# Level 1's SiLU cross attention, from a loop of separate stages over four batch elements to one unrolled pipeline

## What was changed

The loop and its stages give way to one function, `silu_cross`, that writes all four elements out as one list of events in order of a nominal time; each engine walks the list and does its own. Preparation of the next element and the finish of the one before are set between the attention's steps. A step is now two heads: two score matmuls from the two halves of the partitions, one SiLU over 1024 columns, one product with the mask over 1024 columns. Every fourth product is GpSimd's, as are the norms; the mask is multiplied in place, in a ring of five. The stacks are filled by DMAs from SBUF to SBUF, 64 of 64 KB for an element, in place of the matmuls with `repeats`. The projection of V is 256 columns wide in place of 512. In `window_ffn` one of GpSimd's two rotary products of a tile goes to VectorE, and two small loads are issued ahead of a large one.

```diff
...
                         pool.wait_ge(scaled, g + 1)
...
-                        for z in range(2):
-                            tab = tab_c[:, i, z, :].unsqueeze(1).to_broadcast([P, H, DH])
-                            nc.gpsimd.tensor_tensor(heads(roped[:, i % 2, :])[:, z], heads(unit[:, i % 2, :])[:, z],
-                                                    tab, ALU.mult).then_inc(straightened, 1)
+                        tab = tab_c[:, i, 0, :].unsqueeze(1).to_broadcast([P, H, DH])
+                        nc.gpsimd.tensor_tensor(heads(roped[:, i % 2, :])[:, 0], heads(unit[:, i % 2, :])[:, 0],
+                                                tab, ALU.mult).then_inc(straightened, 1)
...
@@ -2085,6 +2084,10 @@
                         dve.wait_ge(tables_done, 2 * (n // B + 1))
                         if g:
                             dve.wait_ge(roped_done, g)
+                        if g >= 2:
+                            dve.wait_ge(filled, filled_by("tr", (g - 2) // NT, 2 * ((g - 2) % NT) + 1))
+                        nc.vector.tensor_tensor(heads(roped[:, i % 2, :])[:, 1], heads(unit[:, i % 2, :])[:, 1],
+                                                tab_c[:, i, 1, :].unsqueeze(1).to_broadcast([P, H, DH]), ALU.mult)
                         for lo in (0, R):
                             ins = nc.vector.tensor_tensor(heads(rot[:])[:, :, :, lo:lo + R],
                                                           heads(unit[:, i % 2, :])[:, :, :, R - lo:DH - lo],
@@ -2093,7 +2096,7 @@
                         ins.then_inc(crossed, 1)
                     elif kind == "rope":
                         g = NT * n + i
-                        dve.wait_ge(straightened, 2 * (g + 1))
+                        dve.wait_ge(straightened, g + 1)
                         dve.wait_ge(crossed, g + 1)
                         nc.vector.tensor_tensor(roped[:, i % 2, :], roped[:, i % 2, :], rot[:], ALU.add)\
                             .then_inc(roped_done, 1)
...
+def silu_cross(nc, A, C, ident, X_all, Y_all, ctx_all, logits, zeros, zeroed):
+    STEPS, GROUPS, RING, O_RING, M_RING = 32, 4, 5, 2, 2
+    STEP = 1.6
+    PERIOD = STEP * STEPS
...
+        for i in range(STEPS):
+            put(STEP * i, "score", m, i)
+            put(STEP * i + 0.4, "silu", m, i)
+            put(STEP * i + 1.5, "mask_pool" if i % 4 == 2 else "mask_dve", m, i)
+            if i % 2:
+                put(STEP * (i + 2) + 0.3, "weigh", m, i // 2)
+        for g in range(GROUPS):
+            put(STEP * (8 * g + 10), "take", m, g)
+        for t in range(NT):
+            at = PERIOD + 4.9 + 3.2 * t
+            put(at, "mix", m, t)
+            put(at + 2.0, "mix_add", m, t)
+            put(at + 2.4, "y_stats", m, t)
+            put(at + 3.4, "y_rows", m, t)
+            put(1.0 + 1.6 * t, "x_add", m + 1, t)
+            put(2.0 + 1.6 * t, "x_stats", m + 1, t)
+            put(3.0 + 1.6 * t, "x_rows", m + 1, t)
+            put((0.5, 0.6, 45.5, 48.7)[t], "mask_load", m + 1, t)
+            put(43.5 + 3.2 * t, "mask_set", m + 1, t)
+        for c in range(DC):
+            put(PERIOD + 22.7 + 0.5 * c, "yt", m, c)
+            put(PERIOD + 23.4 + 0.5 * c, "yt_copy", m, c)
+            put(14.5 + 0.5 * c, "xt", m + 1, c)
+            put(15.2 + 0.5 * c, "xt_copy", m + 1, c)
+            for x, at in ((1, 1.7 + 3.2 * c), (0, 17.7 + 3.2 * c)):
+                put(at, "qk", m + 1, 2 * (1 - x) + c)
+                put(at + 1.8, "high", m + 1, 2 * (1 - x) + c)
+                put(at + 2.5, "low", m + 1, 2 * (1 - x) + c)
+            put((9.7, 26.5)[c], "v", m + 1, c)
+            put((11.6, 28.4)[c], "v_copy", m + 1, c)
+        put(PERIOD + 26.0, "logit", m, 0)
+        put(PERIOD + 26.6, "logit_copy", m, 0)
+        put(7.5, "stack", m + 1, 1)
+        put(23.5, "stack", m + 1, 0)
+        return out
+    order = [event[1:] for event in sorted((e for m in range(-1, B + 1) for e in frame(m)), key=lambda e: e[0])]
...
+        wq, wk, wv = (sb(n, [P, DC, D]) for n in ("wq", "wk", "wv"))
...
+        HL = sb("HL", [P, 2, 2, DC, N], F32R)
+        stacks = [sb(f"stack{i}", [P, 2, 8, N], F32R) for i in range(2)]
+        V = [sb(f"V{i}", [P, NT, 512]) for i in range(2)]
+        mask_int = sb("mask_int", [P, 2, N], I32)
+        mask = sb("mask", [P, NT, N])
+        W = sb("W", [P, RING, 2 * BANK])
+        ONT = sb("ONT", [P, GROUPS, N])
+        SB = [es.enter_context(nc.psum_tensor(f"l1_S{i}", [P, 2 * BANK], F32)) for i in range(2)]
+        M = [es.enter_context(nc.psum_tensor(f"l1_M{i}", [P, BANK], F32)) for i in range(M_RING)]
+        O = [es.enter_context(nc.psum_tensor(f"l1_O{i}", [P, BANK], F32)) for i in range(O_RING)]
...
+            def masked(s):
+                n, i = s // STEPS, s % STEPS
+                if i % 4 == 2:
+                    return masked_pool, nth_mask["mask_pool"][(n, i)] + 1
+                return masked_dve, nth_mask["mask_dve"][(n, i)] + 1
+            def both_heads(s):
+                return W[:, s % RING, :].rearrange("p (r q) -> p r q", r=2)
+            def mask_of(i):
+                return mask[:, (i % 8) // 2, :].unsqueeze(1).to_broadcast([P, 2, N])
+            def stack_part(queue, n, x, part):
+                p, s, j = part // 8, part // 2 % 4, part % 2
+                low = s // 2 if x == 0 else s % 2
+                queue.dma_start(stacks[n % 2][64 * j + 16 * s:64 * j + 16 * (s + 1), x, p::4, :].bitcast(F32),
+                                HL[32 * p + 16 * j:32 * p + 16 * (j + 1), low, x, :, :].bitcast(F32))\
+                    .then_inc(stacked, 16)
+            @block.sync
+            def _(sp):
+                for dst, name in ((wk, "Wk"), (wv, "Wv"), (wq, "Wq"), (wo, "Wo")):
...
+                    elif kind == "stack":
+                        sp.wait_ge(dve_took, nth_dve[("low", n, 1 if i else 3)] + 1)
+                        if n >= 2:
+                            sp.wait_ge(scored, STEPS * (n - 1))
+                        for part in range(32 if n else 16):
+                            stack_part(sp, n, i, part)
...
+                def rstd_of(moments, t, x):
+                    done[0] += 1
+                    nc.gpsimd.tensor_scalar(var[:], moments[:, t, 1:2], EPS, 1.0, ALU.add, ALU.mult)\
+                        .then_inc(var_done, 1)
+                    pool.wait_ge(var_done, done[0])
+                    nc.gpsimd.tensor_tensor(rstd[:, x, t:t + 1], var[:], power[:], ALU.pow).then_inc(rstd_done, 1)
+                    pool.wait_ge(rstd_done, done[0])
+                for kind, n, i in order:
+                    g = NT * n + i
+                    if kind == "x_rows":
+                        pool.wait_ge(x_moments, g + 1)
+                        rstd_of(mv, i, 0)
+                        nc.gpsimd.tensor_scalar(tile(Y_all, n, i), tile(X_all, n, i), mv[:, i, 0:1], rstd[:, 0, i:i + 1],
+                                                ALU.subtract, ALU.mult).then_inc(x_normed, 1)
...
+                    elif kind == "mask_pool":
+                        s = STEPS * n + i
+                        pool.wait_ge(silu_done, s + 1)
+                        pool.wait_ge(masks_set, NT * n + (i % 8) // 2 + 1)
+                        nc.gpsimd.tensor_tensor(both_heads(s), both_heads(s), mask_of(i), ALU.mult)\
+                            .then_inc(masked_pool, 1)
+            @block.tensor
+            def _(pe):
+                pe.wait_ge(w_landed, 128)
...
+                    elif kind == "qk":
+                        q, c = i >= 2, i % 2
+                        if q:
+                            pe.wait_ge(act_took, nth_act[("xt_copy", n, DC - 1)] + 1)
+                        dst = claim(kind, n, i)
+                        for d in range(DC):
+                            ins = nc.tensor.matmul(dst[:], (wq if q else wk)[:, d, c * P:(c + 1) * P],
+                                                   XNT[:, d, :] if q else ctx_all[:, n, d * N:(d + 1) * N],
+                                                   start=(d == 0), stop=(d == DC - 1))
+                        ins.then_inc(filled, 1)
...
+                    elif kind == "score":
+                        s, p, kt = STEPS * n + i, 2 * (i // 8) + i % 2, (i % 8) // 2
+                        if i == 0:
+                            pe.wait_ge(stacked, 16 * 64 * (n + 1))
+                        if s >= 2:
+                            pe.wait_ge(silu_done, s - 1)
+                        for r in range(2):
+                            rs = slice(64 * r, 64 * r + 64)
+                            ins = nc.tensor.matmul(SB[s % 2][:, r * BANK:(r + 1) * BANK],
+                                                   stacks[n % 2][rs, 1, p, kt * P:(kt + 1) * P],
+                                                   stacks[n % 2][rs, 0, p, :], start=True, stop=True)
+                        ins.then_inc(scored, 1)
+                    elif kind == "weigh":
+                        last = STEPS * n + 2 * i + 1
```

(75 more changed lines are left out.)

169 lines of the change are left out of this document (added).

## The program it belongs to

```python
x = x + _L0_ffn_ref(_layernorm(x), ...)
x = x + _L1_xattn_ref(_layernorm(x), ctx, ctx, mask, ...)   # this one
x = x + _L1_ffn_ref(_layernorm(x), ...)                     # starts with logits = x_normed @ gate_W.T

def _L1_xattn_ref(query, key, value, mask, Wq, bq, Wk, bk, Wv, bv, Wo):   # 16 heads of 16
    q, k, v = split_heads(query @ Wq.T + bq), split_heads(key @ Wk.T + bk), split_heads(value @ Wv.T + bv)
    scores = einsum('bhqd,bhkd->bhqk', q, k) * 0.25
    scores = where(mask == 0, -1e9, scores)
    attn = silu(scores)                                      # 0 where masked
    return einsum('bhqk,bhkd->bhqd', attn, v).reshape(B, Sq, 256) @ Wo.T
```

## Where the time went without the edit

| what | us |
|---|---|
| median of 3 runs | 3623.61 (3621.66 to 3625.98) |
| the profiled execution's own time | 3621.89 |
| its span | 3620.1 |
| `window_ffn` ends | 1316 |
| first and last SiLU of level 1's attention start | 1374.9 and 1746.3 |
| the routing stage after it starts | 1776 |

### Profiler output for the unedited kernel

How to read it: one execution, slowest core, us unless ns; L and a number is a source line. 1 busy time by engine, 2 the same in 40 slices (tenths; PEclk the granted TensorE clock), 3 DMA queues, 4 the chain that set the end, 5 groups by cost and what they waited for, 6 DMA issues and landing times. The chain is left out here.

```text
span 3620.1 us, 57535 instructions
## 1 busy us (share of the span) xinstructions
PE 2964.3 (82%) x18176; PEld 2114.7 (58%) x18176; DVE 1928.9 (53%) x3537; ACT 1511.2 (42%) x2947; POOL 1732.8 (48%) x2051
## 2 busy tenths in 40 slices
PE   3888679998888867877599999989995899792994
PEld 1333255555555533333399999955564899451994
DVE  2666343444444316554677666645554566352664
ACT  0555333333333315554455555524443456110552
POOL 1010454445454300000099888855543888554786
PEclk7999889999999978877799999999997899896997
DMA  6222100000000010000266666520003788211884
GB/s 182 47 55 39 51 4 4 2 20 24 12 4 4 3 41 12 0 12 12 82 211 222 208 205 210 183 73 19 13 1 95 212 231 231 70 30 46 232 232 140
DMA packets 146399, 314.35 MB, mean 87 GB/s; under 512 B 18276, under 2 KB 84038, under 8 KB 145095
## 3 DMA queue, kind: packets, MB, share of 16 engines
q1 hardware_dynamic: 130886, 278.85, 25.8%
q0 software_dynamic: 9216, 25.18, 2.1%
q10 hardware_dynamic: 6144, 8.40, 1.3%
HBM read 246.31 MB, written 47.19 MB: 81 GB/s over the span
## 5 line engine op out<-in xcount | busy, mean ns | idle before, releaser
L931 POOL TENSOR_TENSOR exp_w_low<-exp_raw,exp_w_high 128x256 fp32r<-128x256 f32 x464 | 381.4, 823 | 572.0 <-ACT exp_w_high L1027 572.0
L937 POOL TENSOR_TENSOR exp_h_low<-exp_hidden,exp_h_high 128x256 fp32r<-128x256 f32 x464 | 504.1, 1087 | 144.8 <-DVE exp_hidden L1079 144.2
L976 PE MATMUL exp_H<-exp_x_high,exp_w_high 128*128 128x256 f32 x1856 | 532.6, 287 | 25.8 <-DVE exp_hidden L1079 14.7
L976 PE MATMUL exp_H<-exp_x_low,exp_w_high 128*128 128x256 f32 x1856 | 531.1, 286 | 0.0
L976 PE MATMUL exp_H<-exp_x_high,exp_w_low 128*128 128x256 f32 x1856 | 530.8, 286 | 0.0
L1027 ACT ACTIVATE exp_w_high<-exp_raw 128x768 fp32r<-128x768 f32 x464 | 388.6, 838 | 120.9 <-DMA exp_raw<-in_L_weights 120.9
L1071 DVE TENSOR_TENSOR exp_w_low<-exp_raw,exp_w_high 128x512 fp32r<-128x512 f32 x464 | 367.9, 794 | 70.6 <-ACT exp_w_high L1027 70.5
L976 PEld LDWEIGHTS exp_H<-exp_x_high,exp_w_high 128*128 128x128 f32 x1856 | 362.5, 195 | 27.9 <-issue 15.6
L1039 ACT ACTIVATE exp_gated<-exp_H 128x256 f32<-128x256 f32 x464 | 178.4, 384 | 474.5 <-PE exp_H L976 413.2
L1079 DVE TENSOR_TENSOR exp_h_high<-exp_gated,exp_H 128x256 fp32r<-128x256 f32 x464 | 194.4, 419 | 337.6 <-ACT exp_gated L1039 262.8
L976 PEld LDWEIGHTS exp_H<-exp_x_low,exp_w_high 128*128 128x128 f32 x1856 | 362.6, 195 | 0.0
(11 more groups left out here) (291 smaller groups left out, 6032.2 us busy)
## 6 DMA issues: line engine op xcount, KB each, us to landing
exp_raw<-in_L_weights SPq DMA_DIRECT2D x124, 768.0 KB, 4.5
exp_raw<-in_L_weights SPq DMA_DIRECT2D x216, 384.0 KB, 3.5
exp_X<-xs SPq DMA_DIRECT2D x85, 256.0 KB, 4.6
os<-const_sb SPq DMA_DIRECT2D x85, 256.0 KB, 4.2
cr_stack<-cr_HL SPq DMA_DIRECT2D x128, 64.0 KB, 2.6
cr_stack<-cr_HL ACTq DMA_DIRECT2D x128, 64.0 KB, 2.6
xs<-zeros SPq DMA_DIRECT2D x1, 5888.0 KB, 20.2
t_mask_int<-in_maskT SPq DMA_DIRECT2D x4, 1024.0 KB, 4.7
```

What stands on the lines that cost most here:

```text
L931: nc.gpsimd.tensor_tensor(w_low[u][:, f, W13:], raw[:, f, W13:], w_high[u][:, f, W13:], ALU.subtract).then_inc(w2_split, 1)
L937: nc.gpsimd.tensor_tensor(h_low[:, f, :], hidden[:, f % 2, :], h_high[:, f, :], ALU.subtract)\
L976: ins = nc.tensor.matmul(H[f % RING][:, a * TS:(a + 1) * TS], w[u][:, f, cols], x[u][:, c, :], start=(c == 0 and k == 0), stop=(c == DC - ...
```

## On the chip

Change in run time: -3.0%.

| | us |
|---|---|
| before, in the same comparison | 3622.64 |
| after | 3513.43 (3511.09 to 3516.01) |
| ratio | 0.9698, 95% interval 0.9681 to 0.9715 |
| span of the profiled execution after | 3509.8 |

The kernel is 3% faster, by 109 us, where 191 had been forecast; 3513 lies well outside the range of 3410 to 3466. `window_ffn` now ends at 1310 us and routing starts at 1666.5: the stretch took 464 us by the same marks before (the last instruction of `window_ffn` ended at 1312.5 us, 3.5 before the 1316 of the table) and takes 356.5 after, and `window_ffn` ends 2.5 us earlier.

A forecast was written before the change was run, and what follows sets the result against it. TensorE was to bound the attention at 55 us an element; preparation 43, periods between 205 and tail 20 made 268 us for 459, 191 less. Forecast 3433 us, between 3410 and 3466, chance of faster 0.97.

The forecast's parts named there:

- the stretch: Level 1's attention with its loads, from 1316 to 1775 us: 268 us forecast for 459, 191 less.
- the overlap of the stages: In the attention, the pipeline runs an element's 66 us of projections, norms and copies under the attention's steps.
- The four elements: Between preparation and tail: four periods less what prologue and tail already hold, 205 us.
- TensorE bounds it: In the attention's pipeline, TensorE is the fullest engine and sets the period, 55 us for an element.
- stretched: VectorE's 44 us of masks and small work for an element, said to lengthen where GpSimd works beside it.
- some 0.95 of full speed: Clock of a TensorE kept busy in the attention: 65 us at about 0.8 become 55 us.
- The first element's preparation: Ahead of the attention, left bare: loads, norms, projections, issue of the stacks, landing and gaps, 43 us.
- The tail: After the attention: output projection, norm and logits, 20 us.
- The rotary product moved to VectorE: In `window_ffn`, the rope product moved from GpSimd to VectorE roughly balances: no term.
- The rival of the prediction: In the attention, GpSimd's in-place masks hold the ring of five and slow VectorE: 3.5 us steps, 3635 us; slower, chance 0.02.

## Review

### Why the prediction was wrong

The direction was right, and so was the overlap of the stages; that TensorE then bounds the loop was not. The run of stages, in which 66 of an element's 111 us lay beside the attention, became one pipeline of 68 us for an element, and the kernel 109 us faster (ratio 0.9698, interval 0.9681 to 0.9715). The size was wrong: 356.5 us for the stretch instead of 268. By the terms of the sum:

- **The four elements, forecast 205 us, took 272.4.** This is the step that failed: "TensorE bounds it". Its work was sized nearly right, 216 us where 205 were counted, but it also stood idle for 56 us. The main cause is the quarter of the mask products on GpSimd, 35 of the 67 us missed here: with all of them on VectorE the kernel takes 3473.05 us, 40 less than the change, and the four elements 237.4.
- **GpSimd beside VectorE, written off as "stretched", was the largest thing left out.** The prediction had VectorE at 44 us of an element and GpSimd under 40, both under TensorE's 55, and so dropped both. Those sums were near (46.6 and 37.5 us measured); what they did to each other was left out. A product of GpSimd with two operands in SBUF doesn't run beside one of VectorE: it stops it. VectorE's product took 1655 ns in the mean, up to 3362, and 1223 with GpSimd's quarter left out. When GpSimd multiplied a tile that nobody needed, beside a kernel with all masks on VectorE, that kernel went from 3473 to 3546 us; why by as much as 73 stays open. The Trainium skill, "GPSIMD Engine Reference", section "Key points", says that GpSimd shares its SBUF interfaces with VectorE and contends with its instructions that have two SBUF inputs. The traces here agree, with these numbers. The kernel before had it in view: in `window_ffn` VectorE's crossed rotary products ran at the same time as GpSimd's straight ones, and took 691 ns at the least and 1536 in the median (in the kernel after, with one straight product fewer on GpSimd, the median is 683). Here are min, median and max in the kernel before:

```profile
L2089 DVE TENSOR_TENSOR wf_rot<-wf_unit,wf_tab_s x64: 691/1536/1764, 426.4 to 1193.4; 128x512 f32<-128x512 f32 x64
```

- **The path through a step mattered, not only the shares of the engines.** TensorE walks one list and stands before the products with V until the slower of two masks is there. GpSimd's tile comes after 2.36 us where VectorE needs 1.22. With fills of 2.55 us in the place of the product, which leave VectorE at 1224 ns, the four elements took 252.5 us, and 232.6 with neither product nor fill: about 20 us are lateness and, against the change's 272.4, 20 are the stopping (20 and 26 by the medians of the whole kernel). Against all masks on VectorE, 237.4 us, the lateness costs 15.
- **The mask in the loop costs the rest.** With no masks at all the four elements took 208.6 us at a granted clock of 0.97: the 205 of the prediction are nearly the time of this kernel, whose TensorE is busy for 196 of 208.6 us. From there to all masks on VectorE are 29 us, which the sum had at nothing. Starting the products with V one step later, in the change as it stands, won 13 us (3499.98), so part of the waits may be the order; in the profiled execution only 4.6 us of that lay in the four elements.
- **The clock went with it.** The prediction had some 0.95 of full speed for a busy TensorE. It was granted 0.88 over the four elements, with 56 us of idle in them; 0.94 with all masks on VectorE; 0.97 with none. TensorE's busy time there was 216, 203 and 196 us, and busy time times granted clock is 190 to 191 us each time: the work is the same, and 13 of the 35 us between the change and all masks on VectorE are the clock, 22 the idle time.
- **The first element's preparation, forecast 43 us, took 56.** Its own terms (loads 8, norms 8, projections 10, twice 10 of issue, landing 3) add up to 49 us and not to 43, so 6 of the 13 are the sum. The term that was short is the stack of q: issued from 1347.1 us, it had landed at 1364.8, 17.7 us for 13 forecast, with the 16 DMA engines at 0.9 of their time or more, mask loads among them: the transfers set it, not the issue. The loads took 9.7 us for 8. ScalarE's half of the issues of k's stack held it for 10.8 us, and TensorE waited 7.5 of them for a bank, as the forecast's 10 had it.
- **The tail, forecast 20 us, took 28.5.** Its terms began with the output projection, but 5.4 us passed first with the last mask products, the last products with V and a copy. The projection's matmuls took 9.0 us, and four norms followed one another on GpSimd at 2.25 us each, until 1657.6.
- **The rotary product moved to VectorE was no term, and rightly.** It took a mean of 729 ns there, the crossed products beside it fell from a mean of 1312 ns to 968, and `window_ffn` ended 2.5 us earlier. Part of that may be the earlier small loads; the two weren't tried apart.

The three misses, 67, 13 and 8.5 us, are the 88 us between 268 and 356.5. The kernel's time missed by 80: the stretch before was 464 us by these marks where 459 were counted, and `window_ffn` ended earlier. The rival of the prediction, a loop held to 3.5 us a step by GpSimd's in-place masks, named both effects and had them far too large: a step took 2.1 us. Its 3635 us doesn't follow from its terms either: four elements of 112 and bare ends of 43 and 20 are 511 us, 52 above 459, which gives about 3676.

### What to carry to other kernels

Before a part of one engine's work is given to GpSimd, look at the operands: if its instruction reads two tiles of SBUF while VectorE does the same, count the two engines as one, and add the longer latency where an engine waits for that tile in order. Here a quarter of VectorE's mask products moved away made the kernel 40 us slower than leaving it there. When stages are merged, a bound by the fullest engine is what a loop would take if nothing in its path were late; take that path (score, SiLU, mask, product with V) from rows and compare it with the distance in the order of the instructions.

### What the runs showed of the hardware

- The exclusion works in both directions and holds small instructions too. In the kernel with all masks on VectorE, GpSimd's sum on 128x1, 0.19 us alone, took 1.24 us when it began 0.03 us behind a product of VectorE:

```profile
1433.20 1.22 POOL L2830 TENSOR_SCALAR Y_all<-X_all,l_mv,l_rstd 128x256 f32<-128x256 f32 x1
...
1437.12 1.24 POOL L2819 TENSOR_SCALAR l_var<-l_mv 128x1 f32<-128x1 f32 x1
```
```profile
1433.82 1.20 DVE L3026 TENSOR_TENSOR l_W<-l_W,l_mask 128x1024 f32<-128x1024 f32 x1
...
1437.09 1.22 DVE L3026 TENSOR_TENSOR l_W<-l_W,l_mask 128x1024 f32<-128x1024 f32 x1 [2.07 <-ACT l_W L2971]
```

- A GpSimd instruction with one tile as operand didn't stop VectorE. The norm that began at 1433.20 and the product of VectorE that began inside it, at 1433.82, both took their time alone; over the 128 products of that kernel the longest took 1448 ns (1218 in the median), with 24 norms of tiles on GpSimd in the same stretch. The Trainium skill, "SBUF — State Buffer", section "SBUF: two separate sides", calls the shared pair an exclusive lock that the first holds for its whole instruction while the other fully blocks. For the products with two operands the trace agrees (2.36 us on GpSimd, VectorE's first beside it some 2.4 in place of 1.2 us, as three took 4.84 for 3.65); for the norm that was already running it doesn't.
- 2 MB from SBUF to SBUF in 32 transfers of 64 KB, issued from two queues in the change, took 17.7 us from the first issue to the last landing, 118 GB/s. Loads of the mask ran in the last part of it, and the 16 DMA engines' busy share was 0.91 before them and full with them.
- Three fills by GpSimd, which read nothing and took 2.55 us together, left VectorE's products beside them at a mean of 1224 ns, where GpSimd's product of two operands made it 1655.
